# Expert tiles taken image by image, with the weight copies of a tile divided between ScalarE and VectorE

### Which function is being tuned?

```python
logits = xt @ Wr + br
probs = jax.nn.softmax(logits, axis=-1)
top_p, top_idx = jax.lax.top_k(probs, TOP_K)
weights = top_p / top_p.sum(axis=-1, keepdims=True)
...
xe = xn[None, :, :] * ln_g[:, None, :] + ln_b[:, None, :]
h = jax.nn.gelu(jnp.einsum('end,edh->enh', xe, W1) + b1[:, None, :], approximate=False)
y = jnp.einsum('enh,ehd->end', h, W2) + b2[:, None, :]
...
out = (weights[:, :, None] * sel).sum(axis=1)
```

### What was edited?

The table in HBM has a part for each image. The tile table is made once for each image. Image 0's tiles begin when image 0's 16 scatters have landed; the first 5 scatters of image 1 are issued ahead of the tiles, and the other 11 one for each of the first tiles. The number of tiles is a constant for each image, 23, so 46 in all where it was 39. The first weight matrix of each tile is copied by ScalarE, two tiles ahead, right behind the gelu of the tile before. The ring of result tiles is 8 deep, where it was 4. Image 0's results are loaded back after the load of tile 31, and added during tiles 34 to 41; only image 1's stand behind the last tile. The places of tokens are counted with 3 matmuls for each image.

```diff
-SPAN = T
-TILES = (2 * T + NE * (P - 1)) // P
-SLOT_ROWS = NE * SPAN + NE * P
-WROW = C + 1
...
 NI = B
 HT = NT // NI
+SPAN = T // NI
+GT = (2 * SPAN + NE * (P - 1)) // P
+TILES = NI * GT
+IMAGE_ROWS = NE * SPAN + NE * P
+SLOT_ROWS = NI * IMAGE_ROWS
+WROW = C + 1
+
+YR = 8
+AHEAD = 5
...
-        y_at = ring[:, 1, 3 * HID:4 * HID].rearrange("p (k c) -> p k c", c=C)
+        y_at = ring[:, 4, 2 * HID:2 * HID + YR * C].rearrange("p (k c) -> p k c", c=C)
...
             sp.wait_ge(sum_done, STEPS - 4)
             sp.dma_start(w2_sb, W2.rearrange("e (b p) c -> p (e b) c", p=P)).then_inc(s_w2, 16)
 
-            sp.wait_ge(tiles_known, 2)
-            sp.wait_ge(s_scatter, 16 * 2 * NT)
+            def results_back(q, tiles):
+
+                for i in range(YR):
+                    sp.wait_ge(s_y[i], 16 * len(range(i, tiles, YR)))
+                for c in range(2):
+                    first = T * c + CH * q
+                    sp.dma_start(y_back[:, q, c, :, :], y_rows[first:first + CH, :].rearrange("(n p) c -> p n c", p=P)
+                                 ).then_inc(s_back[q], 16)
+
+            out_v = out.rearrange("b h w c -> (b h w) c").rearrange("(q n p) c -> q p n c", p=P, n=CH // P)
             for k in range(TILES):
+                if k % GT == 0:
+                    sp.wait_ge(tiles_known, 2 * (k // GT + 1))
+                    sp.wait_ge(s_scatter[k // GT], 16 * 2 * HT)
                 at = sp.value_load(tab_i[0:1, 1, k:k + 1], min_val=0, max_val=SLOT_ROWS - P)
                 wait(sp, x_turned, k - 3)
                 wait(sp, dest_read, k - 3)
                 sp.dma_start(xs[:, k % 4, :], slots[bass.ds(at, P), :]).then_inc(s_xs[k % 4], 16)
-
-            for i in range(4):
-                sp.wait_ge(s_y[i], 16 * len(range(i, TILES, 4)))
-            for q in range(NQ):
-                for c in range(2):
-                    first = T * c + CH * q
-                    sp.dma_start(y_back[:, q, c, :, :], y_rows[first:first + CH, :].rearrange("(n p) c -> p n c", p=P)
-                                 ).then_inc(s_back[q], 16)
-            out_v = out.rearrange("b h w c -> (b h w) c").rearrange("(q n p) c -> q p n c", p=P, n=CH // P)
-            for q in range(NQ):
+                if k == GT + 8:
+                    sp.wait_ge(q_made, NQ)
+                    for q in range(NQ // NI):
+                        results_back(q, GT)
+                if k == TILES - 2:
+                    for q in range(NQ // NI):
+                        sp.wait_ge(final, 8 * (q + 1))
+                        sp.dma_start(out_v[q], t_tok[:, 4 * q:4 * q + 4, :]).then_inc(s_out, 16)
+
+            for q in range(NQ // NI, NQ):
+                results_back(q, TILES)
+            for q in range(NQ // NI, NQ):
                 sp.wait_ge(final, 8 * (q + 1))
                 sp.dma_start(out_v[q], t_tok[:, 4 * q:4 * q + 4, :]).then_inc(s_out, 16)
             sp.wait_ge(s_out, 16 * NQ)
...
-            counts(spare_row, [[P, 4]], 2 * T, 1).then_inc(sort_const, 1)
-
-            pool.wait_ge(sort_const, 9)
+            for g in range(NI):
+                counts(base_e[g].rearrange(by_en, e=NE), [[SPAN, NE], [0, HT]], IMAGE_ROWS * g).then_inc(sort_const, 1)
+                counts(tile_row[g], [[P, GT]], IMAGE_ROWS * g).then_inc(sort_const, 1)
...
+            pool.memset(run_mask.rearrange(by_en, e=NE)[:, :, 0], 0.0).then_inc(sort_const, 1)
+
+            pool.wait_ge(sort_const, 13)
             pool.wait_ge(s_pads, 16 * NE)
             pool.wait_ge(dest_made, 2)
-            for g in range(NI):
...
-                    for n in range(HT * g, HT * g + HT):
-                        if c and n % 4 == 0:
-                            pool.wait_ge(copied, n // 4 + 1)
-                        pool.indirect_dma_start(
-                            slots[:, :], bass.IndirectOffsetOnAxis(ap=slot_i[:, NT * c + n:NT * c + n + 1], axis=0),
-                            rows[c][:, n, :], None).then_inc(s_scatter, 16)
+
+            def scatter(g, i):
+
+                c, n = i // HT, HT * g + i % HT
+                if i == 0:
+                    pool.wait_ge(slots_known, g + 1)
+                    pool.wait_ge(norm_dve, NORM_DVE["xn", g])
+                    pool.wait_ge(norm_act, NORM_ACT["xn", g])
+                if c and n % 4 == 0:
+                    pool.wait_ge(copied, n // 4 + 1)
+                pool.indirect_dma_start(
+                    slots[:, :], bass.IndirectOffsetOnAxis(ap=slot_i[:, NT * c + n:NT * c + n + 1], axis=0),
+                    rows[c][:, n, :], None).then_inc(s_scatter[g], 16)
+
+            for i in range(2 * HT):
+                scatter(0, i)
+            for i in range(AHEAD):
+                scatter(1, i)
             for k in range(TILES):
+                if AHEAD + k < 2 * HT:
+                    scatter(1, AHEAD + k)
                 pool.wait_ge(dest_read, k + 1)
                 pool.wait_ge(y_ready, k + 1)
                 pool.indirect_dma_start(
...
             act.preload_act_table_set("gelu_and_others")
             for g in range(NI):
                 act.activation(v[g]["th"], v[g]["gap"], ACT.Tanh, scale=0.5).then_inc(weighed, 1)
+            def first_weights(k):
+
+                if k % GT == 0:
+                    act.wait_ge(tiles_known, 2 * (k // GT + 1))
+                expert = act.value_load(tab_i[0:1, 0, k:k + 1], min_val=0, max_val=NE - 1)
+                wait(act, o_ps, k - 2)
+                act.activation(w1_at[:, k % 3, :], w1_sb[:, expert, :], ACT.Copy).then_inc(w1_ready, 1)
+
+            act.wait_ge(s_w1, 16)
+            first_weights(0)
+            first_weights(1)
             for k in range(TILES):
                 act.wait_ge(h_ps, k + 1)
-                act.wait_ge(w_ready, 3 * (k + 1))
+                act.wait_ge(w_ready, 2 * (k + 1))
                 wait(act, o_ps, k - 1)
                 for hb in range(HB):
                     act.activation(gel[:, k % 2, hb, :], bank[k % 2][:, P * hb:P * hb + P], ACT.Gelu,
                                    bias=b1_at[:, k % 3, hb:hb + 1]).then_inc(h_act, 1)
+                if k + 2 < TILES:
+                    first_weights(k + 2)
...
-                link(dve.tensor_tensor(w["chosen"], w["picked"][:, 0:EN], w["picked"][:, EN:2 * EN], ALU.add))
-                dve.tensor_reduce(w["of_expert"], w["chosen"].rearrange(by_en, e=NE), AX.X, ALU.add).then_inc(chosen_known, 1)
+                dve.tensor_tensor(w["chosen"], w["picked"][:, 0:EN], w["picked"][:, EN:2 * EN], ALU.add).then_inc(chosen_known, 1)
+                dve.wait_ge(chosen_known, 2 * g + 1)
+                link(dve.tensor_tensor_scan(w["run"], run_mask, w["chosen"], 0.0, ALU.mult, ALU.add))
+                dve.tensor_tensor(w["earlier"], w["run"], w["chosen"], ALU.subtract).then_inc(chosen_known, 1)
 
...
+            def tile_table(g, total):
+
+                link(dve.tensor_tensor(over, total.unsqueeze(2).to_broadcast([P, NE, HT]), thresh, ALU.is_gt))
+                link(dve.tensor_reduce(tiles_of, over, AX.X, ALU.add))
+                link(dve.tensor_tensor_scan(last_tile, ones[:, 0:NE], tiles_of, 0.0, ALU.mult, ALU.add))
+                link(dve.tensor_scalar(skips, tiles_of, -float(P), float(SPAN), ALU.mult, ALU.add))
+                wide = [P, GT, NE - 1]
+                link(dve.tensor_tensor(past, tile_no, last_tile[:, 0:NE - 1].unsqueeze(1).to_broadcast(wide), ALU.is_ge))
+                link(dve.tensor_tensor(skipping, past, skips[:, 0:NE - 1].unsqueeze(1).to_broadcast(wide), ALU.mult))
+                link(dve.tensor_reduce(tile_e, past, AX.X, ALU.add))
+                link(dve.tensor_reduce(first_row, skipping, AX.X, ALU.add))
+                link(dve.tensor_tensor(first_row, first_row, tile_row[g], ALU.add))
+                dve.tensor_copy(tab_i[:, 0, GT * g:GT * g + GT], tile_e).then_inc(tiles_known, 1)
+                dve.tensor_copy(tab_i[:, 1, GT * g:GT * g + GT], first_row).then_inc(tiles_known, 1)
+                dve.wait_ge(tiles_known, 2 * (g + 1))
+
+            expert = {}
+
+            def weights(k):
+
+                expert[k] = dve.value_load(tab_i[0:1, 0, k:k + 1], min_val=0, max_val=NE - 1)
+                wait(dve, o_ps, k - 2)
+                dve.tensor_copy(w2_at[:, k % 3, :], w2_sb[:, expert[k], :]).then_inc(w_ready, 1)
+                dve.tensor_copy(b1_at[:, k % 3, :], vec[:, ROW_B1:ROW_B1 + NE * HB].rearrange("p (e h) -> p e h", e=NE)
+                                [:, expert[k], :]).then_inc(w_ready, 1)
...
             take_second(1, None)
             second_norm(1)
-            choose(1, bank[3][:, 0:EN])
-            gap(1)
-            number(1, bank[0][:, 0:EN])
-
...
-            link_all(2 * NI)
-
+            tile_table(0, bank[7][:, EN:EN + NE])
             dve.wait_ge(s_b2, 16)
             dve.wait_ge(s_w1, 16)
             dve.wait_ge(s_w2, 16)
-            dve.wait_ge(tiles_known, 2)
...
-            def weights(k):
-
```

(150 more changed lines are left out.)

8 lines of the change are left out of this document (removed).

### Where does the old version spend its time?

The page is one execution under the profiler, slowest core; times in us unless marked ns, Lnnn a source line. Parts: engine busy times, 40 slices in busy tenths (PEclk is TensorE's granted clock), DMA queues, the critical chain, the costliest instruction groups (busy, mean ns, idle before and its releaser), DMA issues.

```text
span 1059.2 us, 8880 instructions
## 1 busy us (share of the span) xinstructions
PE 866.3 (82%) x2467; PEld 406.7 (38%) x2467; DVE 915.9 (86%) x853; ACT 599.9 (57%) x981; POOL 872.4 (82%) x322
## 2 busy tenths in 40 slices
PE   5748888988898889888988898898989789408992
PEld 3313333433343334333333343233333235408992
DVE  6169999999999999999999999999999997516674
ACT  1455756665667565847575666666565445404551
POOL 3059999999999999999999999999999991653441
PEclk9779998999999999999999899999989889558997
DMA  3245356565746565655556353544565340112224
GB/s 89 118 202 181 142 198 164 199 167 196 202 185 179 198 170 215 180 201 164 209 154 238 110 210 120 200 158 162 182 221 197 119 139 1 41 40 59 66 62 132
DMA packets 58053, 163.33 MB, mean 154 GB/s; under 512 B 6548, under 2 KB 36644, under 8 KB 41620
## 3 DMA queue, kind: packets, MB, share of 16 engines
q1 hardware_dynamic: 55076, 158.03, 44.7%
q0 software_dynamic: 2272, 4.67, 1.3%
q10 hardware_dynamic: 656, 0.07, 0.0%
HBM read 147.00 MB, written 15.75 MB: 154 GB/s over the span
## 4 chain that ended last, share of the span: by engine, by line
DVE 33%; POOL 22%; PE 19%; issue 17%; ACT 5%; DMA 2%; DVEq 1%; SPq 0%; POOLq 0%; ACTq 0%
DVE ring L827 21%; POOL ring L464 12%; DVE ring L812 7%; PE y_ps L1201 6%; PE work L1151 3%; POOL dt L441 3%; POOL u L444 3%; POOL ring L455 3%; PE da_ps L1346 2%; PE y_ps L1354 2%; POOL slot_rows L508 1%; ACT da_ps L621 1%; ACT L568 1%; PE da_ps L1099 1%; ACT L572 1%
## 5 line engine op out<-in xcount | busy, mean ns | idle before, releaser
L464 POOL TENSOR_TENSOR ring<-ring,c_rep 128x2048 f32<-128x2048 f32 x127 | 572.4, 4529 | 28.5 <-DVE ring L827 28.4
L827 DVE TENSOR_TENSOR_SCAN ring<-da_ps,ring 128x1024 f32<-128x1024 f32 x256 | 570.4, 2268 | 5.3 <-ACT da_ps L621 5.3
L1201 PE MATMUL y_ps<-ring,ident 128*128 128x512 f32 x1024 | 486.8, 622 | 70.6 <-POOL ring L464 70.5
L621 ACT ACTIVATE da_ps<-dt,decay 128x512 f32<-128x512 f32 x512 | 330.0, 681 | 166.5 <-DVE ring L827 165.9
L1201 PEld LDWEIGHTS y_ps<-ring,ident 128*128 128x128 f32 x1024 | 196.9, 198 | 350.0 <-issue 231.6
L812 DVE TENSOR_TENSOR ring<-u_ps,b_rep 128x2048 f32<-128x2048 f32 x96 | 217.5, 2267 | 28.3 <-ACT u_ps L598 14.8
L1151 PE MATMUL work<-xpad,w_conv 128*128 128x512 f32 x256 | 127.3, 642 | 22.3 <-ACT xi L558 20.9
L455 POOL TENSOR_TENSOR ring<-u,b_rep 128x2048 f32<-128x2048 f32 x32 | 145.2, 4538 | 0.0
L1151 PEld LDWEIGHTS work<-xpad,w_conv 128*128 128x128 f32 x256 | 50.9, 204 | 94.9 <-issue 63.1
L737 ACT ACTIVATE ring<-da_ps,ring 128x128 f32<-128x128 f32 x156 | 44.5, 368 | 68.4 <-PE da_ps L1346 67.0
L514 POOL DMA_INDIRECT y_rows<-ring,idx_i x39 | 37.9, 972 | 53.5 <-DVE ring L1071 53.0
(11 more groups left out here) (217 smaller groups left out, 622.0 us busy)
## 6 DMA issues: line engine op xcount, KB each, us to landing
b_rep<-bc_rows SPq DMA_DIRECT2D x64, 1024.0 KB, 4.8
c_rep<-bc_rows SPq DMA_DIRECT2D x64, 1024.0 KB, 4.8
slot_rows<-pad_row SPq DMA_DIRECT2D x8, 1096.5 KB, 12.6
ring<-slot_rows SPq DMA_DIRECT2D x39, 64.5 KB, 1.9
xpad<-in_L_ffn_W_dram SPq DMA_DIRECT2D x1, 2048.0 KB, 10.4
c_rep<-y_rows SPq DMA_DIRECT2D x8, 256.0 KB, 5.1
bc_rows<-xdbl SPq DMA_DIRECT2D x16, 64.0 KB, 2.3
out_dram<-b_rep SPq DMA_DIRECT2D x4, 256.0 KB, 2.4
```

The lines of the kernel that those rows point to most:

```text
L464: pool.tensor_tensor(ring[:, step % RING, :], ring[:, step % RING, :], c_rep[:, g, :], ALU.mult).then_inc(cmul_done, 1)
L621: act.activation(da_ps[:, CH * (2 * p + i):CH * (2 * p + i) + CH], dt[:, n % 2, d, :], ACT.Exp, scale=decay[:, place(n)[0], d, s:s + 1]).t ...
L827: dve.tensor_tensor_scan(h, a, h, 0.0, ALU.mult, ALU.add).then_inc(scan_done, 1)
L1201: ins = pe.matmul(y_ps[d][:, :], ident[:, :], ring[:, step % RING, CH * i:CH * i + CH], start=False, stop=(SG * g + i == S - 1))
```

### What were the times without the change?

| what | us |
|---|---|
| median of 3 runs (lowest to highest) | 1060.14 (1058.1 to 1061.44) |
| the profiled execution: its time, its span | 1060.9, 1059.2 |
| TensorE busy from 980 to 1000 us, granted clock 1.00 | 19.53 |
| VectorE, ScalarE, GpSimd busy in the same 20 us | 14.05, 10.86, 9.23 |
| granted clock of TensorE from 910 to 940 us | 0.50 |
| tile table of the experts written (end of the last copy) | 933.33 |
| first scatter of image 0, of image 1 starts | 904.30, 930.23 |
| last of 23 final additions listed by the chain ends | 1056.43 |

### What was predicted before the run?

TensorE was taken to pace the tiles before, ScalarE's 2.18 us per tile slightly exceeding its 2.10 after. Start, tiles and tail summed as 1060.1 - 24.3 + 19.4 - 4 = 1051 us, range 1044 to 1059.

### Faster or slower?

New time over old: 0.9848, so faster.

The changed kernel took 1044.39 us (median of 4 runs, 1043.23 to 1044.84), the kernel before 1060.79 us beside it (4 runs, 1058.10 to 1061.93): a ratio of 0.9848, with a 95% interval of 0.9831 to 0.9865. That is 16.4 us less, inside the predicted range of 1044 to 1059 us, 0.4 us from its fast end. The profiled execution of the changed kernel has a span of 1041.5 us, 17.7 less than the span of 1059.2 before.

The account below looks back on a forecast made before the run.

Parts of the forecast that it names:

- the early start: Ahead of tile 0: image 0's tiles no longer wait for image 1's scatters, first product near 932, 24.3 us gained in the sum.
- 8.2 us from the beginning of the last scatter to the first product: Ahead of tile 0: delay read from the kernel before, added to image 0's last scatter at 923.85 to give about 932.
- Image 1's scatters between image 0's results cost next to nothing: Image 0's tiles: image 1's scatters, two per tile on GpSimd for 11 tiles, end long before tile 23 wants them.
- The failed step: Tile stage before: TensorE, busy 19.53 of 20 us, sets the pace; VectorE has slack, so taking its copy is worth nothing.
- The mis-sized term: Tile stage after: ScalarE needs 2.18 us per tile against TensorE's 2.10; expected 2.2 each, 101 us for 46 tiles.
- The 0.47 us for reading the expert: ScalarE, each tile: reading the expert's number was to cost about 0.47 us, as VectorE shows ahead of its copy.
- a misread end: Tile stage before: 39 tiles were taken to run from 956.33 to 1038.16, 2.10 us each.
- The tail: Behind the last tile: four loads and 16 additions instead of eight and 32, 4 us off the 21 us after 1038.16.

### Why was the prediction right, and where steps of it were not?

**The main cause** of the 16.4 us is the early start of image 0's tiles, as forecast. From the last product of the state space block to the first product of a tile the changed kernel took 46.8 us, the one before 72.7: 25.9 us less. With only the overlap undone (all scatters ahead of all tiles, the rest of the change kept) the kernel took 1064.25 us, 19.9 us more than the changed kernel and more than the 1060.8 us of before; the first tile started 21.0 us later. The prediction had 24.3 us for the early start. It took 8.2 us from the beginning of the last scatter to the first product, but that is counted from the scatter before the last (948.14); the last began at 949.41, 6.9 us ahead of the product, which makes the term 25.6 us. In the changed kernel it was 7.6 us (919.80 to 927.4), 1.4 of them since VectorE's table of image 1's tiles stood ahead of the scaling of tile 0, which the prediction did not have. It had not counted the shorter counting of the slots either: with the long counts put back alone the kernel took 1047.67 us, 3.3 us more, 2.3 of them ahead of the first tile.

**Image 1's scatters between image 0's results cost next to nothing**, as forecast: without them among the tiles the 46 tiles took 95.7 us instead of 96.7.

**The failed step**: "In the tile stage before, TensorE sets the pace", so that "taking a copy from it is worth nothing in itself", it being VectorE. It was read from a busy share of 19.53 of 20 us. But the kernel before with that copy alone given to ScalarE took 1055.49 us, 5.3 us less, and the changed kernel with the copy back on VectorE 1052.05 us, 7.7 us more, 6.5 of them in the tiles. What paced the tiles before was a loop through both engines. The timeline of the kernel before, 985 to 991 us, has one turn of it:

```profile
985.94 0.29 DVE L1071 TENSOR_TENSOR ring<-y_ps,dt 128x128 f32<-128x128 f32 x1 [0.28 <-PE y_ps L1354]
...
986.70 0.43 DVE L1052 COPY ring<-xpad 128x512 f32 x1 [0.47 <-issue]
...
987.04 0.42 DVE L1053 COPY ring<-ring 128x512 f32 x1
...
987.50 0.41 DVE L1061 TENSOR_SCALAR ring<-da_ps,vec 128x128 f32<-128x128 f32 x1
...
987.96 0.97 PEld L1346 LDWEIGHTS da_ps<-ring 128*128 128x128 f32 x8 [0.39 <-DVE ring L1061]
```

Behind a second product (end at 985.80) VectorE adds the bias, reads the expert, copies two matrices and scales a tile (end at 987.91), and the first product of that tile waits for it (987.96). TensorE stood waiting so ahead of 22 of the 39 first products. In a stretch with nothing but tiles on the compute engines, 966 to 994 us, a tile took 2.12 us; in the changed kernel, without the copy on VectorE, it took 1.95. The busy share hid this, since the 8 instructions of a first product behind such a wait are shown as 1.16 us and those that follow on one another add 0.89. The weight loads show it: 25.19 us busy of 28 before, 27.32 after, with the same 17 for each tile. The Trainium skill, Perfetto Trace Analysis, section Identifying the Most-Contended Engine, says that the matmul busy share is no good measure of how near TensorE is to its limit, and that the busy share of the weight loads should be looked at, beside the share of the peak rate; by that rule this trace agrees (matmuls 96% busy before, loads 90%).

**The mis-sized term**: 2.2 us for each tile, for ScalarE was thought to need 2.18. In the same stretch of 28 us ScalarE was busy 23.57 us in 14.4 tiles, 1.64 each. The 0.47 us for reading the expert, taken over from VectorE, is not there: 44 copies on ScalarE had 0.4 us of idle time ahead of them in all. So the 46 tiles took 96.7 us from first to last product, not 101.2, although the eight tiles with two final additions between them took 2.15 to 2.44 us each (0.73 us on VectorE). The forecast had 19.4 us more for the tiles, the runs 13.4. Of the 6.0 us between them, 4.5 are this. The other 1.5 are a misread end: 39 tiles were put at 81.8 us, to 1038.16, but that is where the second product of the tile before the last ends. One row follows it:

```profile
1038.48 1.16 PE L1354 MATMUL y_ps<-ring 128*128 128x128 f32 x8 [0.34 <-ACT ring L737]
```

They took 83.3 us, 2.14 each.

**The tail** was forecast 4 us shorter and was 2.4 us shorter. Half of the additions did go, but those that stayed were put in an order in which each one waits for the one just ahead: 16 took 6.84 us, where 24 took 6.39 us before. With the order of before put back alone these 16 took 4.66 us, the tail 15.2 us instead of 17.4, 4.6 less than before the change, and the kernel 1040.97 us. The half that went among the tiles was not free: the eight tiles that hold it took 18.2 us (996.53 to 1014.70), where eight at 1.95 would take 15.6. By this estimate the 2.6 us lost there are as much as the tail gained; no run of the changed kernel has all additions behind the tiles.

The sum, from the profiles: 1059.2 - 2.8 (up to the block's last product, unexplained) - 25.9 + 13.4 - 2.4 = 1041.5 us of span. The forecast was right in sign and range, by a main term of about the right size, but its gain of 9 us was little more than half of the measured 16.4: the start was off by 1.6 us, the tiles by 6.0, the tail by 1.6 the other way, and 2.8 us came from a part for which it had no term.

### What carries over to other kernels?

Before an engine is called the limit at 96% busy, compare the time of one unit of work where it waits with that where it doesn't. If they differ (here 1.16 and 0.89 us for 8 matmul instructions), a second engine is in the loop, and work taken from that one can pay (here 0.17 us of 2.12 for each tile). A stage that waits for all of a transfer can often start with the part that came first, even at the price of padding (here 7 more tiles for a start 21 us earlier). When work is divided or moved, look at its new order and at what each piece waits for: additions that each wait for the one just ahead undid about half of a gain that their number had brought (2.2 of 4.6 us).

### What did the runs show of the hardware?

- 16 additions of 128 x 128 on VectorE took 6.84 us when each one waited for the semaphore of the one just ahead (they started 0.39 and 0.49 us apart by turns), and two runs of 8 took 2.19 us each (0.26 from start to start) when the sum that an addition needs was four instructions old. Each of them signals a semaphore in both orders.
- Reading the expert's number from the table and using it for an address left VectorE idle about 0.5 us ahead of its copy in every kernel, but ScalarE only 0.4 us in 44 copies. That ScalarE's sequencer reads ahead while the gelus run, and that VectorE's can't since it stands at the wait for a product, fits these rows, but was not tested.
- TensorE's granted clock was 0.50 (1.2 GHz) from 910 to 930 us, when it was busy about half of the time (5.52 and 5.12 of 10 us), and 0.88 on the mean from 930 to 940 us, busy throughout with tiles. The first two first products took 2.08 and 1.71 us in the chain, later ones 0.89 to 1.16. This is no price of the early start: the kernel before, whose tiles began at 956.1, has 1.71 and 1.12 us for the same two (granted clock 0.64 from 955 to 960), and the one with the overlap undone, from 949.2, 1.74 and 1.71 (0.50 from 949 to 952).
